# Attention in float32 on four 32-row strips of TensorE, in place of stacked bfloat16 parts

**Profile.** The page is one execution under the profiler, slowest core; times in us unless marked ns, Lnnn a source line. Parts: engine busy times, 40 slices in busy tenths (PEclk is TensorE's granted clock), DMA queues, the critical chain, the costliest instruction groups (busy, mean ns, idle before and its releaser), DMA issues.

```text
span 809.5 us, 10562 instructions; the slowest of 8 cores (798.9 to 809.5 us)
## 1 busy us (share of the span) xinstructions
PE 649.0 (80%) x3964; PEld 374.3 (46%) x3964; DVE 422.0 (52%) x809; ACT 283.8 (35%) x449; POOL 165.5 (20%) x235
## 2 busy tenths in 40 slices
PE   4669798229999999966965979998996599844988
PEld 2216587102444448841433556645574144432556
DVE  3977525328988823456872442381222787444312
ACT  2362312003677771120643542044100067610610
POOL 1853703001345100120120131020001111230100
PEclk9857999555999999985997899979687599976999
DMA  8900001550010000084006005000200300144000
GB/s 257 326 10 1 0 1 21 66 59 2 2 56 3 2 2 1 0 162 74 2 2 78 2 2 65 14 2 11 50 0 11 49 2 3 24 53 43 3 1 13
DMA packets 25714, 29.86 MB, mean 37 GB/s; under 512 B 6216, under 2 KB 22088, under 8 KB 24896
## 3 DMA queue, kind: packets, MB, share of 16 engines
q1 hardware_dynamic: 24592, 26.70, 17.3%
q0 software_dynamic: 1072, 2.49, 1.9%
HBM read 14.68 MB, written 0.26 MB: 18 GB/s over the span
## 4 chain that ended last, share of the span: by engine, by line
PE 64%; DVE 14%; DMA 7%; SPq 4%; issue 4%; ACT 4%; POOL 2%; DVEq 0%; ACTq 0%; POOLq 0%
PE score L636 16%; PE pv L831 10%; PE score L807 9%; PE row L756 8%; PE row L636 7%; DVE peaks L1185 7%; DMA stacks<-part 6%; PE row L903 6%; SPq L617 4%; DVE exact L1275 2%; PE score L913 1%; PE row L842 1%; PE row L643 1%; PE score L978 1%; POOL stacks L1535 1%
## 5 line engine op out<-in xcount | busy, mean ns | idle before, releaser
L1185 DVE TENSOR_REDUCE peaks<-row 128x1 f32<-128x512 f32 (+3 forms) x352 | 201.8, 624 | 98.7 <-PE row L756 58.9
L1404 ACT ACTIVATE probs<-score 128x1024 f32<-128x1024 f32 (+1 forms) x168 | 165.2, 983 | 81.2 <-PE score L807 58.2
L756 PE MATMUL row<-stacks 96*128 96x512 bf16 (+3 forms) x352 | 124.8, 422 | 59.9 <-DMA stacks<-part 56.0
L636 PE MATMUL score<-nT,wide 128*128 128x256 f32 x432 | 111.3, 414 | 7.9 <-issue 4.9
L807 PE MATMUL score<-stacks 99*128 99x256 bf16 (+1 forms) x672 | 110.2, 281 | 1.6 <-DMA stacks<-peak_part 0.8
L831 PE MATMUL pv<-probs,values 128*17 128x256 f32 (+1 forms) x1344 | 103.7, 381 | 6.5 <-ACT oT L1425 5.1
L636 PEld LDWEIGHTS score<-nT,wide 128*128 128x128 f32 x432 | 86.9, 207 | 29.2 <-issue 17.3
L807 PEld LDWEIGHTS score<-stacks 99*128 99x128 bf16 x672 | 59.9, 101 | 56.9 <-issue 47.0
L756 PEld LDWEIGHTS row<-stacks 96*128 96x128 bf16 x352 | 36.1, 105 | 101.0 <-issue 49.3
L1535 POOL TENSOR_TENSOR peak_rest<-peak_rest,peak_part 8x128 f32<-8x128 f32 x44 | 18.3, 417 | 309.0 <-ACT peak_rest L1417 308.9
L1241 DVE SCALAR_TENSOR_TENSOR silu_g<-silu_g,score 128x512 f32<-128x512 f32 x28 | 19.3, 688 | 100.6 <-ACT silu_g L1434 100.6
(11 more groups left out here) (173 smaller groups left out, 767.5 us busy)
## 6 DMA issues: line engine op xcount, KB each, us to landing
stacks<-part SPq DMA_DIRECT2D x81, 128.0 KB
stacks<-peak_part SPq DMA_DIRECT2D x132, 2.0 KB
stacks<-in_ff_ug SPq DMA_DIRECT2D x1, 2048.0 KB, 10.4
stacks<-part POOLq DMA_DIRECT2D x15, 128.0 KB, 5.7
probs<-in_ff_scale SPq DMA_DIRECT2D x1, 1024.0 KB, 12.3
stacks<-in_ff_down SPq DMA_DIRECT2D x1, 1024.0 KB, 15.6
wide<-in_mod_in SPq DMA_DIRECT2D x1, 1024.0 KB, 13.0
wide<-in_mod_up SPq DMA_DIRECT2D x1, 1024.0 KB, 15.3
```

The costliest lines, as they stand in the source:

```text
L636: last = nc.tensor.matmul(dst, w, v, start=i == 0, stop=i == len(pairs) - 1)
L756: last = nc.tensor.matmul(b.t[:, 0:keys - k0], queries(l, s, g)[0:STACK, h, t * P:t * P + P], keys_of(l)[0:STACK, head_of_keys(kind, h), k ...
L1185: ins = nc.vector.tensor_reduce(peaks[:, m // 4 % 2, h % 4, t:t + 1], b.t[:, 0:keys], AX.X, ALU.max, negate=True)
L1404: nc.scalar.activation(probs[:, n % 2, :, q0:], b.t[:, :, :].rearrange("p a (b t) -> p (a b) t", b=2)[:, :, q0:], ACT.Exp, scale=(8.0 if M ...
```

**Starting point.**

| what | value |
|---|---|
| time, median of 3 runs | 815.67 us (815.31 to 815.8) |
| span of the profiled execution, slowest core | 809.5 us |
| cores | 798.9 to 809.5 us |
| TensorE (PE) busy | 649.0 us, 80% |
| VectorE (DVE) busy | 422.0 us, 52% |
| ScalarE (ACT) busy | 283.8 us, 35% |
| chain that ended last | PE 64%, DVE 14%, DMA 7%, SP's queue 4%, ACT 4% |
| mean granted TensorE clock, slowest core | 0.861 |

**Reference program.**

```python
scores = jnp.einsum('bqhd,bkhd->bhqk', q, k) * scale
attn = jax.nn.softmax(scores, axis=-1)
out = jnp.einsum('bhqk,bkhd->bqhd', attn, v).reshape(b, s, d)
```

**Modification.** Queries and keys stay float32. Four heads lie on four strips of 32 partitions (rows 0, 32, 64, 96), each with 8 or 16 rows of data. The weights of the projections are rearranged by GpSimd so that a projection's output, copied once by ScalarE, already has heads on all four strips; the remaining heads are brought to the strips by DMA copies that shift the partitions (`shift`). Each score or row product then reads 8 to 17 rows of one strip. In a step two strips make scores and the other two make rows. A step now takes two heads by two tiles of 128 keys. The value products of two steps are issued together. The peaks are one float32 row, written by one DMA, and `LEAD` is 7 instead of 11. The splitting, the third parts, the stacking DMAs and the GpSimd work on peaks are gone.

```diff
-STACK = 96
+STRIP = 32
-LEAD = 11
+LEAD = 7
...
-    for name in ("projection", "rest", "second", "parted"):
-        stages += [(name, *p) for p in parts]
+    stages += [("projection", *p) for p in parts]
...
+def strips(m):
+    r = m % 4
+    return (2 * (r % 2), 2 * (r % 2) + 1), r // 2
+def pair_of(n):
+    l, s, g, i = ORDER[n]
+    pair, hp = divmod(i % 4, 2)
+    first = [first_query(l, s, 2 * pair + e) for e in range(2)]
+    return hp, [(2 * pair, first[0], 0), (2 * pair + 1, first[1], H - first[0])], 2 * H - sum(first)
+def products_on(n):
+    return [m for m in (n - 3, n - 2) if n % 2 and m >= 0 and in_span(n, m) and real(m)]
...
+                def row_product(b, m, c, t, k0, keys):
+                    rows = slice(STRIP * c, STRIP * c + dims_of(l))
+                    return nc.tensor.matmul(b.t[:, 0:keys - k0], q_rows[s][rows, jq, t * P:t * P + P],
+                                            keys_of(l)[rows, jk, k0:keys], start=True, stop=not masked_rows(l))
...
+                def wait_rows(m):
+                    if i == 0 and g == 0:
+                        for s2 in halves_seen(l, s):
+                            wait_placed(pe, l, s2, "k")
+                        wait_placed(pe, l, s, "q")
+                    if jq == 2 and i % 4 == 0:
+                        if shifts(l, "k"):
+                            for s2 in halves_seen(l, s):
+                                pe.wait_ge(*shifted[s2]["k"].at(l))
+                        pe.wait_ge(*shifted[s]["q"].at(l))
...
-                    for c in range(4):
-                        h = 4 * j + c
-                        last = nc.tensor.matmul(
-                            bt[:, c, q0:], keys_of(l)[0:STACK + 3, head_of_keys(kind, h), kt * P:kt * P + P],
-                            queries(l, s, g)[0:STACK + 3, h, q0:], start=True, stop=not masked)
+                def scores(n, e):
+                    hp, tiles_, width = pair_of(n)
+                    kt, q0, at = tiles_[e]
+                    for u in range(2):
+                        c = 2 * hp + u
+                        rows = slice(STRIP * c, STRIP * c + dims_of(l) + 1)
+                        last = nc.tensor.matmul(b.t[:, u, at:at + H - q0], keys_of(l)[rows, jk, kt * P:kt * P + P],
+                                                q_rows[s][rows, jq, q0:], start=e == 0, stop=e == 1 and not masked(n))
...
-                        if name == "step" and real(args[0]):
-                            scores(args[0])
+                        now = name == "step" and real(args[0])
+                        if now:
+                            wait_scores(args[0])
+                            scores(args[0], 0)
                         if m is not None:
                             row_scores(m, 0)
                             row_scores(m, 1)
+                        if now:
+                            scores(args[0], 1)
+                        if m is not None and masked_rows(ORDER[m][0]):
+                            mask_rows(m)
+                        if now and masked(args[0]):
+                            mask_scores(args[0])
-                    if name in ("step_on", "last_quad"):
-                        n = args[0] - (name == "step_on")
-                        if (name == "last_quad" or in_span(args[0], n)) and real(n):
-                            values_product(n)
+                    if name == "step_on":
+                        for m in products_on(args[0]):
+                            values_product(m)
...
+                def shift(l, s, what):
+                    rows = rows_at(l, s, what)
+                    wait_placed(sp, l, s, what)
+                    for n, by in enumerate(shifts(l, what)):
+                        slot = slice(DK * (n + 1), DK * (n + 2))
+                        dst = q_rows[s][0:P - by, slot, :] if what == "q" else keys_of(l)[0:P - by, slot, tokens(s)]
+                        sp.dma_start(dst, rows[by:P]).then_inc(*shifted[s][what].next(l, 16))
```

More of the change, by code:

```diff
@@ L91, in will_drain, with fill @@
         self.last = engine
-    def fill(self, key, engine):
-        self.will_drain(engine)
+    def fill(self, key, engine, first=True):
+        if first:
+            self.will_drain(engine)
         return self.filled.next(key)
@@ L293, in make_ring @@
         if m is not None:
-            for t in range(HT):
-                take(("rows", m, t), at + t, at + t)
+            for u in range(2):
+                take(("rows", m, u), at + u, at + u)
         if name == "early":
-            for t in range(HT):
-                take(("early", *args, t), at + t, at + t)
+            for u in range(2):
+                take(("early", *args, u), at + u, at + u)
         if name == "projection" and MIXED[args[0]] != "shared":
-            take((name, *args), at + 2, 10 * PLAN.index(("rest", *args)))
+            take((name, *args), at + 2, at + 2)
         if name in ("nT", "hT", "c", "values", "out", "rank", "nT_own"):
@@ L340, in last_key, with dims_of, slots, value_head @@
     return 2 * (t + 1) * P if l == LAST else T
-def head_of_keys(kind, h):
-    return {"local": h % 8, "shared": 0}.get(kind, h)
+def dims_of(l):
+    return 8 if MIXED[l] == "local" else 16
+def slots(n):
+    l, s, g, i = ORDER[n]
+    j = 4 * g + i // 4
+    return j, {"local": j % 2, "shared": 0}.get(MIXED[l], j)
+def value_head(n, c):
+    l, s, g, i = ORDER[n]
+    j = i // 4
+    return {"local": 2 * c + j % 2, "shared": 0}.get(MIXED[l], 4 * c + j)
+def strips(m):
+    r = m % 4
+    return (2 * (r % 2), 2 * (r % 2) + 1), r // 2
+def pair_of(n):
+    l, s, g, i = ORDER[n]
+    pair, hp = divmod(i % 4, 2)
+    first = [first_query(l, s, 2 * pair + e) for e in range(2)]
+    return hp, [(2 * pair, first[0], 0), (2 * pair + 1, first[1], H - first[0])], 2 * H - sum(first)
+def masked(n):
+    l, s, g, i = ORDER[n]
+    return l == LAST or l == 5 and i % 4 // 2 == s
+def masked_rows(l):
+    return l == 5 or l == LAST
+def products_on(n):
+    return [m for m in (n - 3, n - 2) if n % 2 and m >= 0 and in_span(n, m) and real(m)]
 def build(nc, d, out, values):
@@ L510, in build @@
         own_ready = signal("own_ready")
[L511 to L517, removed]
+        shifted = [{w: signal(f"shifted_{w}{s}") for w in "qk"} for s in range(HALVES)]
+        ones_in = [signal(f"ones_in{s}") for s in range(HALVES)]
+        permuted = signal("permuted")
         peak_in = [signal(f"peak_in{i}") for i in range(2)]
-        ones_ready = signal("ones_ready")
         joined = signal("joined")
-        peak_parts = signal("peak_parts")
         pv_done = signal("pv_done")
@@ L582, in rows_in @@
[L582 to L626, removed]
+        def rows_at(l, s, what):
+            if what == "q":
+                return q_rows[s][:, 0:DK, :]
+            return keys_of(l)[:, 0:1 if MIXED[l] == "shared" else DK, tokens(s)]
@@ L628, in build, with wait_placed, shifts, halves_seen @@
+        def wait_placed(engine, l, s, what):
+            b = score[1].dve if MIXED[l] == "shared" else ring("projection", l, s, what).act
+            engine.wait_ge(*b.at(("proj", l, s, what)))
+        def shifts(l, what):
+            if what == "k" and MIXED[l] in ("local", "shared"):
+                return []
+            return range(dims_of(l), STRIP, dims_of(l))
+        def halves_seen(l, s):
+            return range(HALVES if l != 5 else s + 1)
         folds = [(w, k) for w in range(2) for k in range(DK)]
@@ L722, in values_of @@
                     b.wait_free(pe)
+                    if kind == "shared":
+                        pe.wait_ge(*shared_in.at("all"))
                     for t in range(HT):
@@ new lines, in wait_rows @@
+                def wait_rows(m):
+                    l, s, g, i = ORDER[m]
+                    jq, jk = slots(m)
+                    if i == 0 and g == 0:
[7 more added lines that the diff above has]
+                        pe.wait_ge(*shifted[s]["q"].at(l))
@@ new lines, in row_scores, with mask_rows @@
+                def row_scores(m, u):
+                    l, s, g, i = ORDER[m]
+                    if u == 0:
+                        wait_rows(m)
+                    pair, t = strips(m)
+                    b = ring("rows", m, u)
+                    b.wait_free(pe)
+                    last = row_product(b, m, pair[u], t, H if split(m) else 0, last_key(l, s, t))
+                    if not masked_rows(l):
+                        last.then_inc(*b.fill(("rows", m, u), "dve"))
+                def mask_rows(m):
+                    l, s, g, i = ORDER[m]
+                    pair, t = strips(m)
+                    keys = last_key(l, s, t)
+                    for u in range(2):
+                        b = ring("rows", m, u)
+                        if l == 5:
+                            dst, mask = b.t[:, keys - P:keys], causal[:, 0, :]
+                        else:
```

(161 more changed lines are left out.)

276 lines of the change are left out of this document (81 added, 195 removed).

**Predicted.** TensorE was taken to hold each attention step. From 815.7 us, 50 for stacking waits, 14 for fewer row steps ahead and 10 for clock gave 742 us, between 700 and 795 us; the steps' 15 us was spent on weight loads and waits.

**Outcome.** Change in run time: +25.9%.

The changed kernel takes 1028.45 us (four runs, 1023.65 to 1030.14) against 815.73 us: the ratio is 1.259, 95% interval 1.252 to 1.267. It is 213 us slower.

The account below looks back on a forecast made before the run.

Parts of the forecast that it names:

- shorter idle stretches: On TensorE: less standing still should hold its clock higher, a gain put at 10 us.
- The 50 us of stacking waits: Ahead of each attention span's first row product: TensorE's five waits for stacked copies, 56.0 us, go; about 50 us removed.
- Scores beside rows at 0.88 us a step: In attention steps: all four strips overlap, 0.88 us against 0.97 us before, some 15 us over all steps.
- The forecast's rival: Strips overlap only two at a time: scores and rows take 1.77 us a step, ending at 876 us; slower given 0.17.
- Short waits for the peaks: In attention steps, peaks turned three steps ahead: these waits and twelve weight loads use up the steps' some 15 us.
- fewer row steps ahead: Each of five attention spans runs four fewer row steps ahead, worth some 3 us a span, about 14 us.

**Why the prediction was wrong.**

The forecast was 742 us, faster; the kernel took 1028.45 us against 815.73 us.

- **The main cause: the granted clock.** The forecast expected shorter idle stretches to hold TensorE's clock higher and put 10 us of gain on it. That step failed, and with it every duration taken from a trace at full clock. TensorE did stand still less (96.9 us of the profiled execution, 160.5 us before), yet its mean clock fell from 0.861 to 0.686. Products that read 8 to 17 rows of the array ran at a clock of 0.50 (1.2 GHz) through most of the attention spans, with TensorE busy for 50.00 of 50.00 us. Two pairs of kernels show it from both sides. The old kernel, with its order and types kept but its score and row products cut from 96 to 99 rows down to 16 and 17, fell to 0.50 in the same layer and took 1054.69 us; its exponent's scale was made smaller too, but the new kernel with 32 rows read ran at 1.00 with the same factor. The new kernel with most of its strips read at 32 rows, every column and product kept, returned to 1.00 there and took 880.71 us, where its control with 8 to 17 rows took 1037.14 us: 156 us by the rows alone, most of the 213 us lost. How many rows are enough stays open. So does what else holds the clock: one stretch of causal attention ran at 1.00 with products of 16 and 17 rows and mask products of 128 rows between them.
- **What the Trainium skill says of it.** Its page "TensorE: Matmul & The Clock Gate", under "Part 1: The HAM clock gate", says that the gate follows how busy the engine has been lately, with the half rate for an idle one. Taken as time without gaps, this case's trace does not agree: half rate at 50.00 us busy of 50.00. The rows that a product reads matter too.
- **The 50 us of stacking waits: right.** TensorE's 56.0 us of waits for stacked copies are gone; its row products now stand idle for 3.9 us in all, none of it for DMA.
- **Scores beside rows at 0.88 us a step: too small.** The four strips do overlap: where nothing waits, a step's scores and rows take 0.98 to 1.07 us at full clock (in the kernel that reads 32 rows). One after another, its sixteen shares of 256 columns at 0.22 us would take 3.52 us, so by this estimate the strips are 3.3 to 3.6 times faster. The forecast's rival, strips that overlap only two at a time at 1.77 us, is refuted, though the kernel did end slower. The same page of the Trainium skill, under "Part 3: Packing small matmuls — row/col tiling", gives 3.07 times for four row strips of 32 rows; the trace is somewhat above it. But 0.98 us is no less than the 0.97 us that bfloat16 took before, so the steps had nothing to give.
- **Short waits for the peaks: missed.** The forecast left some 15 us for weight loads and short waits. With 32 rows read, at full clock, four steps take 8.71 us against 6.48 us before. Both row products of a step end together, so VectorE first starves and then holds the banks that the next step's rows need: that next step takes 1.99 to 2.12 us in place of 0.98 to 1.07 us, which is 2.06 of the 2.23 us. Maxima over half the keys shortened this wait and brought 8.71 to 7.92 us. Over 168 steps the difference of 0.56 us a step is some 94 us, an estimate from the local layer that is probably too high, as the causal layers have shorter rows. Set against the 50 us that the removed waits gave, it leaves 44 us, near the 53 us by which the kernel with 32 rows stood above the kernel before beside it (880.71 against 827.75 us). This split over the whole kernel is worked out, not run apart. Whether fewer row steps ahead gave the expected 14 us stays open too; the forecast's own figures (four row steps at 0.76 us in five spans) make it 15.

**What to carry to other kernels.**

Products on strips can overlap more than three times over and still lose: look at the granted clock of the stretch before trusting a duration from one with taller products, and compare clocks first when a kernel grows slower with TensorE busier. If an operand is short, test early whether filling its strip holds the clock; here reading 32 rows for 8 to 17 cost no columns and gave 156 us. The added rows held data of other heads, so those scores were sums over several heads; a usable kernel would need rows of zeros, which no run here tried. And when products are made to end together, the engine that drains them gets its work in bursts, as VectorE did here, so count banks for the burst and not for the mean.

**What was not expected of the hardware.**

- The clock sank to 0.50 with TensorE busy for 50.00 of 50.00 us, and did so with bfloat16 on one strip (40.00 of 40.00 us at 0.50) as with float32 on four. In the kernel cut to 16 rows the value products, unchanged, went from 0.63 to 1.06 us for eight records.
- An added product of 128 rows by 512 columns in each step of the changed kernel did not bring the clock back: the mean of the slowest core rose from 0.686 to 0.714 only, and the time did not fall.
- Products of 16 and 17 rows ran at both levels in one layer: at 1.00 from 578 to 592 us and at 0.50 from 710 to 720 us, the second time scores of 17 rows alone; each time mask products of 128 rows stood among them and TensorE was busy throughout. What decided between the two is not shown.
